# Unread products in the first slot, a gates' bias product in float32r, level copies on ScalarE, and new turns

**Profiler page.** How to read it: one execution, slowest core, us unless ns; L and a number is a source line. 1 busy time by engine, 2 the same in 40 slices (tenths; PEclk the granted TensorE clock), 3 DMA queues, 4 the chain that set the end, 5 groups by cost and what they waited for, 6 DMA issues and landing times. The chain is left out here.

```text
span 620.9 us, 11444 instructions
## 1 busy us (share of the span) xinstructions
PE 545.5 (88%) x4352; PEld 414.3 (67%) x4352; DVE 389.6 (63%) x979; ACT 272.6 (44%) x629; POOL 218.8 (35%) x206
## 2 busy tenths in 40 slices
PE   2786899799999899997899699789999989999596
PEld 1565587576757666767588578567676866767385
DVE  6876747964556745476766764875555874556621
ACT  2501531376651676632522434057754267651232
POOL 5554256202335003352274226601334301435133
PEclk9756999999999999998999799999999999999799
DMA  8000000000000000001000100000000000000000
GB/s 288 24 2 0 2 1 1 1 2 1 2 1 1 1 1 2 1 3 34 1 1 3 34 1 1 1 2 1 1 2 2 1 1 1 1 2 1 17 2 17
DMA packets 6645, 7.10 MB, mean 11 GB/s; under 512 B 696, under 2 KB 5824, under 8 KB 6336
## 3 DMA queue, kind: packets, MB, share of 16 engines
q1 hardware_dynamic: 6592, 6.38, 3.1%
HBM read 5.33 MB, written 1.05 MB: 10 GB/s over the span
## 5 line engine op out<-in xcount | busy, mean ns | idle before, releaser
L885 PE MATMUL banks<-w,big 128*128 128x128 f32 x1024 | 126.0, 276 | 1.4 <-DVE big L1265 0.9
L885 PEld LDWEIGHTS banks<-w,big 128*128 128x128 f32 x1024 | 121.6, 192 | 7.6 <-issue 3.1
L680 ACT ACTIVATE big<-banks,cols 128x512 f32<-128x512 f32 x128 | 88.0, 702 | 78.8 <-PE banks L758 77.8
L590 POOL TENSOR_TENSOR x<-x,big 128x512 f32<-128x512 f32 x32 | 41.7, 1303 | 197.8 <-DVE x L1256 138.0
L756 PE MATMUL banks<-fxh,w1h 128*128 128x512 f32 x128 | 60.2, 470 | 4.3 <-ACT big L680 4.1
L941 PE MATMUL banks<-big 128*64 128x512 f32 (+3 forms) x384 | 57.0, 439 | 0.0
L590 POOL TENSOR_TENSOR x<-x,part 128x512 f32<-128x512 f32 x28 | 35.8, 1279 | 59.2 <-DVE part L1265 59.0
L595 POOL TENSOR_TENSOR rr<-ssv,mhalf 128x16 f32<-128x16 f32 x16 | 46.6, 2912 | 24.7 <-DVE ssv L1326 24.7
L713 ACT ACTIVATE big<-banks 128x512 f32<-128x512 f32 (+1 forms) x96 | 45.1, 546 | 18.3 <-PE banks L926 18.3
L757 PE MATMUL banks<-fxl,w1h 128*128 128x512 f32 x128 | 51.0, 399 | 0.0
L758 PE MATMUL banks<-fxh,w1l 128*128 128x512 f32 x128 | 50.7, 396 | 0.0
(11 more groups left out here) (222 smaller groups left out, 1045.0 us busy)
## 6 DMA issues: line engine op xcount, KB each, us to landing
x<-in_x SPq DMA_DIRECT2D x4, 256.0 KB, 3.1
big<-in_w1L SPq DMA_DIRECT2D x1, 1024.0 KB, 5.8
w<-in_w2L SPq DMA_DIRECT2D x1, 1024.0 KB, 10.6
result<-xout SPq DMA_DIRECT2D x4, 256.0 KB, 2.3
big<-in_WbvT SPq DMA_DIRECT2D x1, 512.0 KB
wbo<-in_WboT SPq DMA_DIRECT2D x1, 512.0 KB
xn<-in_x SPq DMA_DIRECT2D x2, 256.0 KB, 10.4
wa_all<-in_WaT SPq DMA_DIRECT2D x1, 320.0 KB, 3.7
```

Of the source, the lines that this page charges most:

```text
L590: pool.tensor_tensor(y[:, :, :], x[:, :, :], part[n % 2], ALU.add).then_inc(k.gives("f_acc"), 1)
L680: act.activation(hbuf[:, i % HBUF, :], bank_of(use)[:, :], ACT.Relu, bias=b1c[:, i:i + 1]).then_inc(drained(use), 1)
L885: ins = mm(bank_of(use)[:, cs(c)], hbuf[:, i % HBUF, cs(c)], w2[:, i, :], start=(i == 2 * n), stop=(i > 2 * n))
```

**Starting point.**

| what | value |
|---|---|
| time, median of 3 runs | 624.56 us |
| the profiled execution, its own time | 622.64 us |
| its span | 620.9 us |
| mean granted clock of TensorE | 0.957 |
| TensorE matmul (PE) busy | 545.5 us, 88% |
| VectorE (DVE) busy | 389.6 us, 63% |
| ScalarE (ACT) busy | 272.6 us, 44% |
| GpSimd (POOL) busy | 218.8 us, 35% |

**Reference program.**

```python
x = x + _L0_attn_a_ref(_layernorm(x), ...)   # token mix, 4 heads of 32, decay w = exp(-exp(time_decay))
x = x + _L0_ffn_ref(_layernorm(x), ...)
x = x + _L0_attn_b_ref(_layernorm(x), ...)   # 16 heads, Taylor features
x = x + _L0_ffn_ref(_layernorm(x), ...)
...
# attention A
A = w[None, :, :, None] * A + kt[..., None] * vt[..., None, :]
z = w[None] * z + kt
S = jnp.einsum('bhd,bhde->bhe', qt, A)
...
# mixture of experts, E = 8, K = 2
probs = jax.nn.softmax(jnp.einsum('bsd,ed->bse', x, gate_w) + gate_b, axis=-1)
topk_vals, topk_idx = jax.lax.top_k(probs, K)
h = jax.nn.relu(jnp.einsum('bsd,edh->bseh', x, w1) + b1)
expert_out = jnp.einsum('bseh,eho->bseo', h, w2) + b2
sel = jnp.take_along_axis(expert_out, topk_idx[..., None], axis=2)
return jnp.sum(sel * topk_vals[..., None], axis=2)
```

**Patch.**

- `s_run(n)` issues n products of the unit matrix with itself into bank 7, 46 in all, between steps of the first slot. Nothing reads them.
- The powers of the decay come from two exponentials on ScalarE over a ramp; before, VectorE doubled them in seven rounds.
- The levels come in the order 5, 6, 2, 3, 4. The first two are copied by ScalarE block by block, without a mask; the other three by VectorE through the mask.
- The gates are split into a high and a low part, laid out in three groups of 32 rows, and the bias product takes them with b2 in the same manner, as one float32r product with 96 rows in use; before, it was float32.
- The low parts of attention B's weights, and g times Wo, move from GpSimd in the first slot to VectorE steps in the slot after it.
- Every slot has another string of turns, and the second half of the rows has strings of its own; the LayerNorms of rows that do not exist are left out there.

```diff
-LEVELS = range(2, 7)
+LEVELS = (5, 6, 2, 3, 4)
+PLAIN = 2
...
-STEPS_S = ["s_set", "s_w0", "s_pow", "s_mask", "s_w1", "s_lo0", "s_lm", "s_w2", "s_lo2", "s_split", "s_end"]
+STEPS_S = ["s_mask", "s_set", "s_pow", "s_run6", "s_w0", "s_run8", "s_lm", "s_run12", "s_w1", "s_run7", "s_lo0", "s_run13",
+           "s_lo2", "s_lo1", "s_end"]
+STEPS_W = ["s_w2", "s_w3", "s_lo3", "s_lo4", "s_lo5"]
...
+PHASES.update({"a3_f2": ((STEPS_A, 1), (STEPS_F, 0), (STEPS_N, 0)), "b2_f3": PHASES["b0_f1"], "b3_g2": PHASES["b1_g0"][:2]})
+SLOTS = (("a1_f0", "b0_f1", "b1_g0", "a0_g1"), ("a3_f2", "b2_f3", "b3_g2", "g1"))
 TURNS = {
-    "first": "2000122211112111231111111112111111111111132111111321121111121111111",
+    "first": "22022200321131111122211131111111111212111111121111111211111111112121111",
...
+            def s_pow():
+
+                act.wait_ge(S("ramps"), 1)
+                act.activation(wpow[:, :], down[:, :], ACT.Exp, scale=decay[:, 0:1]).then_inc(S("powers"), 1)
+                act.activation(wrev[:, :], up[:, :], ACT.Exp, scale=decay[:, 0:1]).then_inc(S("powers"), 1)
...
+            def a_cp(i):
+
+                if i >= PLAIN:
+                    return
+                if i == 0:
+                    act.wait_ge(S("a_pmat"), k.at("a_pmat", 1))
+                act.wait_ge(S("a_levf"), k.at("a_levf", 2 * HA))
+                n = 2 ** LEVELS[i]
+                blocks = P // (2 * n)
+                for b in range(blocks):
+                    r = slice(2 * n * b, 2 * n * b + n)
+                    d = banks[r, 0:HA, i % 2 * HALF:(i % 2 + 1) * HALF].rearrange("p h (c b n) -> p h c b n", b=blocks, n=n)[:, :, :, b, :]
+                    ins = act.activation(pmat[r, :, :, 2 * n * b + n:2 * n * (b + 1)], d, ACT.Copy)
+                ins.then_inc(k.gives("a_levp"), 1)
...
+            def s_run(n):
+
+                for _ in range(n):
+                    mm(bank[7][:, 0:P], ident[:, :], ident[:, :], start=True, stop=True)
...
             def f_gT():
-                pe.wait_ge(S("f_gate"), k.at("f_gate", 1))
-                transposes("f_gT", lambda c: gate[:, c, :], E)
+                pe.wait_ge(S("f_gst"), k.at("f_gst", 2))
+                transposes("f_gT", lambda c: gst[:, c, :, :].rearrange("p a n -> p (a n)"), 96)
...
-                    ins = mm(bank_of("f_b")[:, cs(c)], gTs[:, cs(c)], b2z[:, :], start=True, stop=True)
+                    ins = mm(bank_of("f_b")[:, cs(c)], gTs[:, cs(c)], b2s[:, :], start=True, stop=True)
...
-            def s_pow():
-                dve.wait_ge(S("w"), 1)
-                copy(wpow[:, 1:2], decay[:, 1:2])
-                settled(copy(wrev[:, P - 1:P], decay[:, 1:2]))
-                n = 1
-                while n < P:
-                    w = wpow[:, n:n + 1]
-                    ts(wpow[:, n + 1:2 * n + 1], wpow[:, 1:n + 1], w, None, ALU.mult)
-                    settled(ts(wrev[:, P - 2 * n:P - n], wrev[:, P - n:P], w, None, ALU.mult))
-                    n *= 2
-                dve.memset(tick[:, :], 0.0).then_inc(S("powers"), 1)
...
+                elif i == 3:
+                    dve.wait_ge(S("wbv_hi"), 1)
+                    tt(wbvl[:, :], wbvin, f32(wbvh[:, :]), ALU.subtract).then_inc(S("b_split"), 1)
...
             def a_cp(i):
 
-                if i == 0:
+                if i < PLAIN:
+                    return
+                if i == PLAIN:
                     dve.wait_ge(S("a_pmat"), k.at("a_pmat", 1))
...
                 tt(gate[:, :, :], both[:, :, :], pr[:, :, :], ALU.mult).then_inc(k.gives("f_gate"), 1)
+                dve.wait_ge(S("f_gate"), k.now("f_gate"))
+                copy(ghi[:, :, :], gate[:, :, :]).then_inc(k.gives("step_f_dve"), 1)
+                dve.wait_ge(S("step_f_dve"), k.now("step_f_dve"))
+                copy(gst[:, :, 0:3:2, 0:E], f32(ghi[:, :, :]).unsqueeze(2).broadcast_to([P, CH, 2, E])).then_inc(k.gives("f_gst"), 1)
+                tt(gst[:, :, 1, 0:E], gate[:, :, :], f32(ghi[:, :, :]), ALU.subtract).then_inc(k.gives("f_gst"), 1)
```

More of the change, by code:

```diff
@@ L70 @@
 STEPS_M, STEPS_N = ["m_stats", "m_xhat", "m_xT"], ["n_stats", "n_xhat", "n_xT"]
-STEPS_A = ["a_mix", "a_proj", "a_norm", "a_scale", "a_qkT", "a_kst", "a_ks", "a_klev0", "a_prod0", "a_q0", "a_klev1", "a_prod1",
[3 rows of a table removed]
+STEPS_A = ["a_mix", "a_proj", "a_norm", "a_scale", "a_qkT", "a_kst", "a_q0", "a_klev0", "a_q1", "a_klev1", "a_qp2", "a_ks",
[3 rows of a table added]
            "a_att", "a_out"]
@@ L133 @@
 BANK_USES, BANK_COUNT = bank_uses()
-STEPS_S = ["s_set", "s_w0", "s_pow", "s_mask", "s_w1", "s_lo0", "s_lm", "s_w2", "s_lo2", "s_split", "s_end"]
-PHASES = {"first": ((STEPS_M, 0), (STEPS_A, 0), (STEPS_S, 0), (STEPS_M, 1)), "a1_f0": ((STEPS_A, 1), (STEPS_F, 0), (STEPS_N, 0)),
+STEPS_S = ["s_mask", "s_set", "s_pow", "s_run6", "s_w0", "s_run8", "s_lm", "s_run12", "s_w1", "s_run7", "s_lo0", "s_run13",
+           "s_lo2", "s_lo1", "s_end"]
+STEPS_W = ["s_w2", "s_w3", "s_lo3", "s_lo4", "s_lo5"]
+PHASES = {"first": ((STEPS_M, 0), (STEPS_A, 0), (STEPS_S, 0), (STEPS_M, 1)), "a1_f0": ((STEPS_A, 1), (STEPS_F, 0), (STEPS_N, 0), (STEPS_W, 0)),
@@ L143 @@
-    "a1_f0": "0101001011100010110000101110011001110100001111011011100001010100000100002000000200020",
-    "b0_f1": "0000101000000100111101100111010001010001000011100001010000110110110100000000011100000001000200000020"
+    "first": "22022200321111131122211131111111111212111111121111111211111111112121111",
+    "a1_f0": "001111103111111011001001111001010000000010310011100110010301000000110003100000002003002020",
+    "b0_f1": "1000010001000010111010101101010001010001010001100001010000110101011000000001010011000000100200000002"
@@ L145 @@
              "0002000",
-    "b1_g0": "0000100010000101100110101101000100001100001100001010000110111010100001000001101001002001000000000000"
-             "0100202",
-    "a0_g1": "0011001010111000001010210111010001110000010110011000100010100011001000000100110001202",
+    "b1_g0": "0000101000001000211110100111001010000011000011100001010000011100110000010000111000010100010200000000"
+             "2000000",
+    "a0_g1": "0110001000010110010010011110111101121001010000011010101100000100111000010000000022000",
@@ L149 @@
+    "a3_f2": "0010101000100011100010000000000001100111101110011111100011111110100100000002000020020",
+    "b2_f3": "0010100000100100111001010101000100001100010111000010100000110110100001000001101000011000102000000000"
+             "2002000",
+    "b3_g2": "1010000001000010110110110110010010010001000011100001010000101100111000010000011100000000100000000000"
+             "0000",
 }
@@ L186, in hybrid_block_kernel @@
         nscale, decay0, gcol, b1c = cols[:, 4:5], cols[:, 5:6], cols[:, 6:7], cols[:, 7:7 + NT]
-        decay = sb("decay", [P, 2])
+        decay = sb("decay", [P, 1])
         wpow = sb("wpow", [P, P + 1])
         wrev = sb("wrev", [P, P + 1])
+        ones, minus, down, up = (sb(n, [P, P + 1]) for n in ("ones", "minus", "down", "up"))
         w1h, w1l = sb("w1h", [P, NT, P], F32R), sb("w1l", [P, NT, P], F32R)
         w2 = sb("w2", [P, NT, P])
-        b2r, b2z = sb("b2r", [E, C]), sb("b2z", [P, C])
+        b2r, b2s = sb("b2r", [E, C]), sb("b2s", [P, C], F32R)
         gw, gwh, gwl = sb("gw", [P, E]), sb("gwh", [P, P], F32R), sb("gwl", [P, P], F32R)
@@ L204, in hybrid_block_kernel @@
         half, sgn = sb("half", [P, 1]), sb("sgn", [P, 1])
-        lmask = sb("lmask", [P, len(LEVELS), CH * 64], U8)
+        lmask = sb("lmask", [P, len(LEVELS) - PLAIN, CH * 64], U8)
         mhalf, phalf = sb("mhalf", [P, 16]), sb("phalf", [P, 8])
@@ L231, in cutr @@
             return bigr[:, at * T:(at + n) * T].rearrange("p (j n) -> p j n", n=T)
-        w1in = cut(31, 4).rearrange("p (i n) -> p i n", i=NT)
-        wbvin = cut(35, 2)
+        w1in = cut(33, 4).rearrange("p (i n) -> p i n", i=NT)
+        wbvin = cut(31, 2)
         wqkin = cut(30).rearrange("p (a n) -> p a n", a=2)
-        lmask_f = cut(29)[:, 0:len(LEVELS) * 64].rearrange("p (i n) -> p i n", n=64)
+        lmask_f = cut(29)[:, 0:(len(LEVELS) - PLAIN) * 64].rearrange("p (i n) -> p i n", n=64)
         xTs = sb("xTs", [P, T + 1])
@@ L272, in hybrid_block_kernel @@
         both = sb("both", [P, CH, E])
-        gTs = sb("gTs", [P, T])
+        gTs, gst, ghi = sb("gTs", [P, T], F32R), sb("gst", [P, CH, 3, 32]), sb("ghi", [P, CH, E], F32R)
         hbuf = cut(34, 6).rearrange("p (i n) -> p i n", i=HBUF)
@@ L389, in run @@
                 k.runs = {"a": (2, 1), "b": (2, 0), "f": (4, 0), "m": (2, 2), "n": (2, 0)}
[L390 to L396, removed]
+                for name in SLOTS[it]:
+                    slot(ORDER[name], "g" in name)
             k.it = None
@@ L488, in s_mask @@
                 pool.memset(lmask_f, 1.0).then_inc(S("pool_setup"), 1)
-                for i, j in enumerate(LEVELS):
+                for i, j in enumerate(LEVELS[PLAIN:]):
                     m = lmask_f[:, i, :].rearrange("p (b n) -> p b n", n=2 ** j)
@@ L498, in s_mask @@
```

(85 more changed lines are left out.)

11 lines of the change are left out of this document (5 added, 6 removed), and 6 rows, old and new, of the table STEPS_A.

**Forecast.** The prediction took the first slot as bound by slow-clocked TensorE alternating with VectorE, and TensorE as the limit from 60 us on. It summed 624.6 - 7 - 3 - 1 - 2 = 611 us, 8 times in 10 between 601 and 621.

**Effect.** The edit saved 1.0% of the run time.

The changed kernel takes 617.72 us (median of 4 runs, 614.54 to 618.54) against 623.66 us before (622.0 to 624.75): a ratio of 0.990, 95% interval 0.9878 to 0.9922. It is about 5.9 us faster, 1.0%, where 13.6 us were forecast.

The account below looks back on a forecast made before the run.

Parts of the forecast that it names:

- 3 us for the bias product: Eight expert phases: 64 records, 9.0 us, become 32 single ones, 5.8 us, saving 3 us on TensorE, the limiting engine.
- 1 us for a LayerNorm: Last rounds: dropping the LayerNorm whose result nobody read saves 1 us.
- 2 us for the turns: The new turns of the slots may be worth 2 us.
- The 7 us forecast for the first slot: First slot: a restored TensorE clock and work moved from VectorE to ScalarE, not all on the path, take 7 us off.
- TensorE at half clock and VectorE handing work back and forth: First slot, 30 to 60 us: slow TensorE busy 22.0 us, VectorE 21.9 us, the two alternating.
- a restored clock: First slot: 46 unread products keep TensorE's clock near 1.00 for most of it, making some 10 us more idle time.
- 25 us of work: First slot: the 46 unread products, two records of 276 to 284 ns each, fill about 25 us of TensorE's idle time.
- VectorE's relief: First slot: VectorE loses the chain of powers and two of five predicated copies, 5.7 us in all, to ScalarE.
- 180 ns for a record: Expert phases: each of the 32 float32r bias product records takes about 180 ns, 5.8 us in all.
- on a VectorE that has room: The weights' low parts put about 3.5 us on VectorE, with no time added to the sum.

**Why the prediction was wrong.**

The direction held, the size did not: 5.9 us were measured where 13.6 us were forecast (the single terms, 7, 3, 1 and 2 us, add up to 13). The step that failed most is the account of what comes behind the first slot (the first attention A with the setup, up to 55.5 us before): 3 us for the bias product, 1 us for a LayerNorm and 2 us for the turns were forecast, and the weight steps that VectorE takes over were put at nothing. There the changed kernel took 566.0 us, the kernel before 565.4 us. The 7 us forecast for the first slot came out at 5.2 us, and the main cause of the measured gain had no term in the prediction: GpSimd is rid of its steps on attention B's weights in that slot, which done alone to the kernel before brought 5.3 us.

**What sets the end of the first slot.** The prediction read it as TensorE at half clock and VectorE handing work back and forth. The row that it lacked was one of GpSimd: its four steps on attention B's weights, 42.93 to 50.56 us, stood ahead of two additions (from 50.54 us) that attention A's result needs, and VectorE sat idle for 1.83 us until 51.90 us for them. With those steps left out of the kernel before (which then computes another output), and nothing else changed but two fills put behind the additions, it took 617.88 us, 0.9917 of before; the whole change took 617.72 us, 0.990. So the main cause of the 5.9 us, as far as the runs show, is that GpSimd's weight steps left the first slot. It is not the only one. With the steps left out of both, the kernel before stands at 0.9917 and the changed one at 0.9859 (614.97 us); with them on VectorE the changed one stands at 0.990. That is 0.8% for the steps gone from GpSimd, 0.6% for the rest of the change, and 0.4% lost by having VectorE do them. Nor is GpSimd's queue the only thing that can set the end: in the changed kernel without the unread products the slot ended at 54.2 us with GpSimd free of these steps and TensorE's clock at half from 28.5 to 48.7 us. The steps were never put back on GpSimd in the changed kernel, so what they would cost there is not known. GpSimd was busy for only 31.2 of those 55.5 us; in the kernel before it still held up the end, by the order of its queue.

**The unread products and the clock.** The prediction gave them the main part of 7 us, "a restored clock". They do restore it: 0.89 in place of 0.50 in 30 to 45 us. Its worth hangs on what else waits. Added alone to the kernel before they left the end of the slot at 55.5 us and the whole 0.8% slower; with GpSimd's steps out as well, they made 617.88 us into 623.12 us; left out of the changed kernel they cost it 2.6 us (620.3 us). Of the three, only in the changed kernel did they make the first slot end earlier, 50.3 us in place of 54.2 us; whether that is due to the work that ScalarE took from VectorE or to the new order of the slot, these runs do not tell. The Trainium skill, page "TensorE: Matmul & The Clock Gate", has the clock gated to 1.2 GHz on an idle array and at 2.4 GHz when it is kept busy (Part 1); the trace agrees, with half clock from 24.4 to 48.3 us in the kernel before, after a stretch of 20 to 25 us in which TensorE was busy for 1.08 us.

**The price of the products.** The prediction multiplied 92 records by 276 ns to 25 us of work. Their busy time in the changed kernel is 13.5 us (5.70, 3.82 and 3.93 us in three windows), 146 ns for each record. The mean ns of a matmul is its latency, and neighbours overlap: 64 records of 284 ns had 9.0 us in the row of before, which already said 141 ns each. The same page of the Trainium skill says it in Part 2, "Step-by-step": the drain of one matmul overlaps the fill of the next. The trace agrees, with 141 and 146 ns of busy time for records of 284 and 275 ns.

**VectorE's relief.** The prediction took 5.7 us off VectorE in the first slot; its busy time there fell by 3.0 us, from 40.1 to 37.1 us. With all level copies put back on VectorE the slot ended at 52.2 us in place of 50.3 us.

**The bias product.** 3 us were forecast. The busy time fell by 3.7 us (9.0 to 5.3 us), but with the product back in float32 the kernel took only 1.2 us more, inside the runs' uncertainty. Where the rest of the saved busy time goes, the runs do not show. The prediction's 180 ns for a record came near the busy time of one (5.3 us for 32, 166 ns), while the records last 289 ns on average.

**Weights' low parts "on a VectorE that has room".** This step failed. The prediction put 3.5 us of work on VectorE and no time on the path. The steps take 5.2 us there (1.22, 2.90 and 1.04 us), VectorE's busy time in the second slot rose from 41.5 to 46.5 us, and leaving the steps out brought the changed kernel from 617.72 to 614.97 us: they cost some 2.7 us, with intervals that just touch. How they cost it in the changed kernel is open: in the profiled executions their own slot gave back 0.5 us of it. With the old turns the way is seen: a level copy stands behind them in VectorE's queue, TensorE waits for it for 3.5 us, and the second slot takes 65.1 us, against 60.0 us in the kernel before.

**The new turns, 2 us, and the dropped LayerNorm, 1 us.** Against the old turns in the changed kernel the new ones, with attention A's steps in their new order, are worth 6.0 us (623.75 us without them), but a part of that only repairs what the moved work does to the old turns: the second slot took 60.0 us before, 65.1 us with the old turns in the changed kernel and 62.7 us with the new ones. The eighth slot, where the LayerNorm of a missing row is left out, took 85.4 us before, 84.7 us with the old turns in the changed kernel and 82.9 us in the change: 1.8 us of it goes with the turns, and 0.7 us with the LayerNorm and the other parts together; the LayerNorm was not tried alone.

The effects of single parts do not add up: undoing the products, the turns or the bias costs 2.6, 6.0 and 1.2 us, together more than the whole change brought. Each is worth what it is worth only beside the others.

**What to carry to other kernels.**

Before a gain is put on a busy or slow engine, find the last wait of the stage and look at who released it and what stood ahead of the releaser in its own queue; an engine with 56% of the stage busy can set its end. Products that only keep the clock up are to be tried in the final order: added alone to the kernel before they cost 0.8% here, and in the changed kernel they brought 2.6 us. When setup work is moved, it should be counted in the queue that takes it, and the order around it has to be written anew.

**What the hardware showed that was not expected.**

The same VectorE product of two tiles in SBUF, the memory beside the engines (128x512), took 0.68 us in the first slot of the kernel before, with GpSimd idle, and 1.39 us at 98.3 us, while GpSimd worked on two steps of its own for all that time. VectorE's weight step of 128x512 took 1.53 and 1.45 us in the changed kernel, beside GpSimd additions:

```profile
99.22 1.27 POOL L584 TENSOR_TENSOR x<-x,big 128x512 f32<-128x512 f32 x1 [2.27 <-DVE big L1311]
99.50 2.90 DVE L1084 TENSOR_TENSOR wqkl<-big,wqkh 128x512 fp32r<-128x512 f32 x2
100.44 1.41 POOL L571 TENSOR_TENSOR big<-big 128x384 f32<-128x384 f32 x1
```

The Trainium skill, page "SBUF — State Buffer", section "Who interferes with whom", says that a VectorE instruction with two SBUF inputs contends with a GpSimd instruction that reads SBUF. The trace agrees with that. Which of the two pays is not always the same. VectorE's 128x1024 subtraction at 92.75 us took 1.22 us; the GpSimd addition that began behind it, at 92.92 us, took 2.18 us in place of the 1.27 us above, and VectorE's product that came next, at 93.88 us, took 1.75 us in place of 0.68 us. In the changed kernel with the old turns the two steps of 128x512 stood at another place, and took 0.68 and 1.75 us:

```profile
L1085 DVE TENSOR_TENSOR wqkl<-big,wqkh x2: 681/1216/1751, 100.1 to 100.7; 128x512 fp32r<-128x512 f32 x2
```

The first of them started before a GpSimd addition, the second ran beside it. So the moved steps were not cheaper throughout: the 128x1024 one went from 2.35 us on GpSimd to 1.22 us, the two of 128x512 from about 1.25 us each to 1.53 and 1.45 us.
